# Moving the evictions of the turned probabilities, and the banks of four small steps, in a software-pipelined attention loop

## The chip, the cores and the metric

One core of a Trainium2 chip (trn2) runs the whole kernel: TensorE (PE in the profile; PEld is its weight load), VectorE (DVE), ScalarE (ACT), GpSimd (POOL), the DMA queues (SP issues most of them), SBUF and eight PSUM banks of 128 partitions by 512 fp32. The metric is device time in microseconds for one execution; lower is better.

## The reference

A latent cross-attention layer followed by a mixture-of-experts layer, both with a residual. B=32 sequences of S=112 queries (D=512) attend to L=375 context rows of 128 numbers, with H=16 heads; then 3584 tokens go to 8 of 64 experts each.

```python
x = x + xattn(layernorm(x), ctx_512, ...)
x = x + moe(layernorm(x), router_w, w1, v1, w2)      # top 8 of 64, at most 64 tokens an expert and step
# xattn
kv_rope = kv_c * cos + rotate_half(kv_c) * sin
q_r     = (q_big from hidden_q) @ W_qr ;  k_r = kv_rope @ W_kr
scores  = einsum('bhsr,bhlr->bhsl', q_r, k_r)
attn    = softmax(scores)
ctx_c   = einsum('bhsl,bld->bhsd', attn, kv_rope)
out     = (ctx_c @ w_kc_kv per head) @ Wo.T
# moe
probs = softmax(x @ router_w.T); top 8; renormalise; per expert: (silu(x w1) * (x v1)) w2, summed per token
```

## The kernel before

The weights are folded first (`fold`), then the queries of all sequences are projected to the context's 128 numbers and stored (`phead`, `pbody`, `plast`). The attention itself is the region called `loop`; behind it the positions of tokens in the experts are counted (`place`), and the experts run from weights that DMA queues bring in.

All fp32 products in the loop are made of three products of split numbers: an upper half in fp32r (names ending in h) and the rest (names ending in l), so each operand that comes out of PSUM is evicted twice: ScalarE writes the upper half, and VectorE subtracts it from the bank to write the lower half.

**The loop's unit.** 112 units (NU), each of 32 query rows with 16 heads, 512 columns in 4 blocks of 128. For unit t:

- `scores` (t, j), four blocks: three matmuls with 376 columns each (kvTh·qpTh, kvTl·qpTh, kvTh·qpTl) into a score bank. VectorE takes the negated maximum out of the bank (L896, `negmax`), ScalarE writes the exponentials (`exp`, L771, `prob`) and with them frees the bank.
- `rinv` and `norm`: VectorE's reciprocal of the row sums (L901), GpSimd's scaling of the probabilities in SBUF (L692).
- `tr` (t, c), three groups of four transposes (L1223) turn the probabilities into banks of 512 columns; ScalarE writes `probTh` (L778), VectorE `probTl` (L906). `probTh` and `probTl` have one buffer.
- `ctx`: nine matmuls (eighteen narrower ones in the 16 units that hold the end of one sequence and the start of the next) of the turned probabilities with the context rows, into bank ACC (6); `ctxsplit` evicts it (`ctxTh` L782, `ctxTl` L911).
- `out` (k, h): sixteen steps of three 512-column matmuls for a token block k of 128 rows, which is four units; four steps in each unit, into bank OUT (7); after the last, VectorE adds x (L928).
- `qsplit`: upper and lower half of the next unit's queries (ScalarE L800, GpSimd L699).

**Small steps between.** For a new sequence i: `rope` (GpSimd, L684 to L689), `kvtr` (three transposes, L1146, and its evictions L790, L921) and `kvsplit` (L786, L916): the loop's "keys". For each token block: `ln2a`, `ln2b` (layer norm; VectorE with a power on GpSimd, L671), `n2tr` (four transposes of the normed rows, L1138, evicted by L817), `logits` (four fp32 products, eight matmuls in the trace, L1269; maximum L946, exponential L822), `route` (top 8, L951 to L960, and DMAs of the rows) and `count` (one or two small matmuls, L1256 and L1259, added by L966).

**What sets the order.** `loop_steps()` writes one list of steps; every engine walks it and does its own part of each step, so the list is each engine's program order. In the list before, iteration t has scores of unit t, context of unit t-2, and, at its end, the turn of unit t-1 (`tr`, on TensorE, ScalarE and VectorE at the same place of the list). SP walks the list too: it loads the queries of the next sequence at `qsplit`, the next context rows at `rope`, and at `route` stores rows and loads x.

**Banks.** `Banks.region` gives each step a bank in the order of the list. In the loop, banks 0 to 2 rotate for `scores`, and before the change also for `kvtr`, `logits` and `count`; banks 3 to 5 rotate for `tr`; bank 6 (ACC) serves `ctx`, and before the change `n2tr` as well. A step on TensorE waits until the last user of its bank has been evicted:

```python
            elif kind in ("fa", "fo", "logits", "count"):
                put((kind, n, 0), s_bank())
...
            elif kind == "n2tr":
                put((kind, n, 0), ACC)
            elif kind == "kvtr" and loop:
                put((kind, n, 0), s_bank())
```

Of the kernel before, what the change touches and what calls it, by code (L numbers as in the profile page):

```python
# [14 lines left out]
B, S, D = 32, 112, 512  # L15
# [4 lines left out]
P = 128  # L20
# [3 lines left out]
LB = 3  # L24
# [3 lines left out]
BLK = 4  # L28
UC = BLK * P
UT = UC // H  # L30
NU = B * S // UT
# [18 lines left out]
NS, NT, T0, ACC, OUT = 3, 3, 3, 6, 7  # L50
# [10 lines left out]
def first_unit(b):  # L61
    return b * S // UT
# [6 lines left out]
def loop_steps():  # L69

    s = []
    for t in range(NU + 10):

        def block_at(lag):
            k, r = divmod(t - lag, UB)
            return k if r == 0 and 0 <= k < TB else None

        keys = [i for i in range(1, B) if first_unit(i) - 2 == t]  # L80
        summed, normed, judged, routed, ended = (block_at(lag) for lag in (9, 10, 11, 12, 13))
        k, quarter = divmod(t - 6, UB)
        s += [("rope", i) for i in keys]
        for j in range(BLK):
            if t < NU:
                s += [("scores", (t, j)), ("exp", (t, j))]
            if j == 1 and ended is not None:
                s += [("count", b) for b in range(B) if (S * b + S - 1) // P == ended]
            if j == 2 and judged is not None:
                s.append(("logits", judged))  # L90
            if j == 1 and t + 1 < NU:
                s.append(("qsplit", t + 1))
            if j == 2 and normed is not None:
                s.append(("ln2b", normed))
            if 0 <= k < TB:
                s.append(("out", (k, quarter * BLK + j)))
            if j == 2 and 0 <= t - 2 < NU:
                s.append(("ctx", t - 2))
            if j == 1 and routed is not None:
                s.append(("route", routed))  # L100
            if j == 3 and t < NU:
                s += [("rinv", t), ("norm", t)]
            if j == 3 and 0 <= t - 2 < NU:
                s.append(("ctxsplit", t - 2))
        if summed is not None:
            s.append(("ln2a", summed))
        if 0 <= t - 1 < NU:
            s += [("tr", (t - 1, c)) for c in range(LB)]
        if normed is not None:
            s.append(("n2tr", normed))  # L110
        s += [(kind, i) for i in keys for kind in ("kvtr", "kvsplit")]
    return s


# [40 lines left out]
class Banks:  # L155
# [8 lines left out]
    def region(self, name, steps, times):  # L164
        count = [0] * 8
        self.turn_s = self.turn_t = 0

        def put(key, bank):
            self.at[(name, *key)] = (bank, self.total[bank] + count[bank], bank)
            count[bank] += 1  # L170

        loop = name == "loop"

        def s_bank():
            self.turn_s += 1
            return (self.turn_s - 1) % (NS if loop else 4)

        def t_bank():
            self.turn_t += 1
            return T0 + (self.turn_t - 1) % NT if loop else 4 + (self.turn_t - 1) % 2  # L180

        for kind, n in steps:
            if kind == "scores":
                put((kind, *n), s_bank())
            elif kind in ("fa", "fo", "logits", "count"):
                put((kind, n, 0), s_bank())
            elif kind == "qr" or kind == "ntr" and name == "fold":
                put((kind, n, 0), ACC + n % 2)
            elif kind == "qp":
                for j in range(2):  # L190
                    put((kind, n, j), n % 2 * 2 + j)
            elif kind == "tr":
                put((kind, *n), t_bank())
            elif kind == "n2tr":
                put((kind, n, 0), ACC)
            elif kind == "kvtr" and loop:
                put((kind, n, 0), s_bank())
            elif kind in ("kvtr", "ntr", "fb"):
                put((kind, n, 0), t_bank())
            elif kind == "ctx":  # L200
                put((kind, n, 0), ACC)
            elif kind == "out" and n[1] == 0:
                put((kind, n[0], 0), OUT)
            elif kind == "bank":
                put((kind, *n), n[1])
        for key, (bank, n, _) in list(self.at.items()):
            if key[0] == name:
                self.at[key] = (bank, n, count[bank])
        self.start[name] = (self.total, count)
        self.total = [a + times * c for a, c in zip(self.total, count)]  # L210

    def use(self, region, it, kind, n, j=0):

        bank, before, per = self.at[(region, kind, n, j)]
        return bank, it * per + before

    def before(self, region, it, bank):

        total, count = self.start[region]
        return it * count[bank] + total[bank]  # L220
# [7 lines left out]
def attention_then_experts(nc, x, ctx, cos_t, sin_t, ident_t, steps_t, cols_t, iota_t, wquery, wkrT, woutput, routerT,  # L228
# [7 lines left out]
    plan.region("pbody", project_steps(False, False), NPP - 2)  # L236
    plan.region("plast", project_steps(False, True), 1)
    plan.region("loop", loop_steps(), 1)
    NQR = 4
    NBEG = 16  # L240
# [23 lines left out]
    with stack:  # L264
# [249 lines left out]
        def nT_at(region, n):  # L514

            return (0, n) if region == "fold" else ((n[0] + 1) % 2, n[1])
# [8 lines left out]
        def ln1_batch(region, p, n):  # L525

            if region == "fold":
                return n, n % 2
            k, i = n
            return (2 * p + k + 1) * PG + i, i % 2  # L530

        def parts(eng, region_steps):
            region_steps("phead", 0, project_steps(True, False))
            with eng.Fori(1, NPP - 1) as p:
                region_steps("pbody", p, project_steps(False, False))
            region_steps("plast", NPP - 1, project_steps(False, True))
            region_steps("loop", 0, loop_steps())
# [3 lines left out]
        def _(sp):  # L541
# [86 lines left out]
            def load_experts(p, k):  # L628
                sp.dma_start(w13s[k][:, :, :, :], w13[p]).then_inc(w13_in[k], 16)
                sp.dma_start(w2s[k][:, :, :, :], w2[p]).then_inc(w2_in[k], 16)  # L630

            loop(loop_steps())

            sp.wait_ge(count_done, B + 1)
# [117 lines left out]
        def _(act):  # L752
# [10 lines left out]
            def step(region, g, kind, n):  # L763
                if kind == "exp":
                    n, j = n
                    if j == 0 and n >= 2:
# [4 lines left out]
                    nc.scalar.activation(prob[n % 2][:, j, :], banks[bank][:, 0:L], ACT.Exp,  # L771
                                         bias=negmax[:, n % 2, j:j + 1], accum_out=rsum[:, n % 2, j:j + 1]
                                         ).then_inc(free[bank], 1)
                elif kind == "tr":
                    n, j = n
                    bank, m = plan.use(region, turn(region, g), "tr", n, j)
                    act.wait_ge(ready[bank], m + 1)
# [13 lines left out]
                elif kind == "ntr":  # L791
                    bank, m = plan.use(region, turn(region, g), "ntr", n)
                    act.wait_ge(ready[bank], m + 1)
                    u, i = nT_at(region, n)
# [80 lines left out]
        def _(dve):  # L875
            def step(region, g, kind, n):
                if kind == "ln1a":
                    b, u = ln1_batch(region, g, n)
# [8 lines left out]
                elif kind == "ln1b":  # L887
                    b, u = ln1_batch(region, g, n)
# [3 lines left out]
                elif kind == "scores":  # L892
                    n, j = n
# [4 lines left out]
                elif kind == "rinv":  # L898
                    bank, m = plan.use(region, turn(region, g), "scores", n, BLK - 1)
                    dve.wait_ge(free[bank], m + 1)  # L900
                    nc.vector.reciprocal(rinv[:, n % 2, :], rsum[:, n % 2, :]).then_inc(rinv_done, 1)  # L901
                elif kind == "tr":
                    n, j = n
                    bank, m = plan.use(region, turn(region, g), "tr", n, j)
                    dve.wait_ge(prob_upper, (n) * LB + j + 1)
# [17 lines left out]
                elif kind == "out" and n[1] == H - 1:  # L923
                    n = n[0]
# [42 lines left out]
                elif kind == "ntr":  # L967
                    b, _ = ln1_batch(region, g, n)
                    bank, m = plan.use(region, turn(region, g), "ntr", n)
                    dve.wait_ge(nT_upper, b + 1)  # L970
                    u, i = nT_at(region, n)
# [472 lines left out]
```

## Time and profile before

| | |
|---|---|
| median of three runs | 1731.61 us (1727.46 to 1732.23) |
| the profiled execution | 1740.58 us; its span 1738.8 us |
| TensorE busy, whole span | 1541.5 us, 89% |
| weight loads busy | 1214.6 us, 70% |
| VectorE, ScalarE, GpSimd busy | 928.5, 760.6, 678.8 us |
| mean granted TensorE clock | 0.955 |

The first score of the loop starts at 303.7 us and the last at 1344.2 us of the span; behind 1382 us come the placement and the experts. Times in the rows are microseconds from the start of the span. A matmul's row is longer than its slot, since matmuls overlap: two matmuls of 512 columns shown with 0.39 each start 0.23 apart.

### The profile page before, as it was taken

To read this page: it belongs to the slowest core of one execution; us is meant where nothing else is said; L and a number is where in the kernel's file an instruction comes from. 1 tells how busy PE (TensorE), PEld (TensorE's weight loads), DVE (VectorE), ACT (ScalarE), POOL (GpSimd) and SP (SyncE) were. 2 spreads that over 40 slices of the span, in tenths; PEclk is the share of its full clock that TensorE was granted. 3 is DMA by queue.
4 is the path that set the end of the run, shared out by engine and by line. 5 is a ranking of instruction groups with operands and counts; after the bars stand their busy time and mean duration, and the time that the engine had idled before them with its cause. 6 is when DMAs were issued, how large, how long until landed. Compare 5 with 4: busy or idle time off the path is not lost.

```text
span 1738.8 us, 24327 instructions
## 1 busy us (share of the span) xinstructions
PE 1541.5 (89%) x8493; PEld 1214.6 (70%) x8493; DVE 928.5 (53%) x2187; ACT 760.6 (44%) x1887; POOL 678.8 (39%) x568
## 2 busy tenths in 40 slices
PE   6899999899999999999999999999999767767776
PEld 4677777788888788888878888788888533323332
DVE  3566664666665656566566656656665522322222
ACT  2333333665555555555555655555565111111111
POOL 1000000655555545555554555555554012312222
PEclk9999999999999999999999999999999868888888
DMA  7544453221211211211111121111110269999894
GB/s 246 183 169 150 165 196 142 85 81 49 79 51 50 67 46 45 68 60 52 52 64 45 46 73 56 51 53 63 46 47 20 96 206 298 287 269 296 290 288 105
DMA packets 64679, 205.74 MB, mean 118 GB/s; under 512 B 6763, under 2 KB 28549, under 8 KB 57413
## 3 DMA queue, kind: packets, MB, share of 16 engines
q1 hardware_dynamic: 54686, 184.92, 32.1%
q0 software_dynamic: 7264, 18.09, 4.5%
q10 hardware_dynamic: 2630, 1.43, 0.3%
q8 instruction: 60, 0.98, 0.2%
q14 instruction: 39, 0.31, 0.1%
HBM read 150.52 MB, written 53.90 MB: 118 GB/s over the span
## 4 chain that ended last, share of the span: by engine, by line
PE 62%; DMA 18%; DVE 10%; ACT 6%; issue 3%; POOL 1%; POOLq 0%; SPq 0%; ACTq 0%; DVEq 0%
PE bank L1277 51%; DMA out_rows<-ysum,si 15%; PE bank L1223 4%; ACT prob L771 4%; DVE probTl L906 3%; DVE negmax L896 3%; DVE ctxTl L911 2%; DMA f_q<-in_wquery 2%; PE bank L1138 2%; ACT ctxTh L782 2%; PE bank L1269 1%; DMA xg<-n_rows,gi 1%; PE bank L1376 1%; PE bank L1202 1%; PE bank L1193 1%
## 5 line engine op out<-in xcount | busy, mean ns | idle before, releaser
L771 ACT ACTIVATE prob<-bank,negmax 128x375 f32<-128x375 f32 x448 | 256.1, 574 | 441.1 <-DVE negmax L896 437.0
L692 POOL TENSOR_TENSOR prob<-prob,rinv 128x1500 f32<-128x1500 f32 x112 | 301.1, 2688 | 252.2 <-DVE rinv L901 252.0
L896 DVE TENSOR_REDUCE negmax<-bank 128x1 f32<-128x375 f32 x448 | 232.2, 541 | 282.8 <-PE bank L1277 282.8
L699 POOL TENSOR_TENSOR qpTl<-qpf,qpTh 128x512 fp32r<-128x512 f32 (+1 forms) x128 | 146.0, 1146 | 230.2 <-ACT qpTh L800 230.2
L906 DVE TENSOR_TENSOR probTl<-bank,probTh 125x512 fp32r<-125x512 f32 x336 | 210.0, 680 | 0.7 <-ACT probTh L778 0.7
L1277 PE MATMUL bank<-kvTh,qpTh 128*128 128x376 f32 x448 | 164.5, 367 | 32.0 <-ACT prob L771 20.8
L1277 PE MATMUL bank<-w_oh,ctxTh 128*128 128x512 f32 x448 | 184.9, 413 | 1.7 <-DVE ctxTl L911 1.4
L1277 PE MATMUL bank<-w_ol,ctxTh 128*128 128x512 f32 x448 | 178.4, 398 | 0.0
L1277 PE MATMUL bank<-w_oh,ctxTl 128*128 128x512 f32 x448 | 176.7, 395 | 0.0
L778 ACT CAST probTh<-bank 125x512 fp32r<-125x512 f32 x336 | 176.4, 609 | 0.5 <-PE bank L1223 0.5
L1223 PEld LDWEIGHTS bank<-ident,prob 128*125 128x125 f32 x1344 | 164.0, 187 | 9.5
L1223 PE MATMUL bank<-ident,prob 128*125 128x128 f32 x1344 | 164.9, 272 | 0.0
L1277 PE MATMUL bank<-kvTh,qpTl 128*128 128x376 f32 x448 | 150.4, 336 | 0.0
L1277 PE MATMUL bank<-kvTl,qpTh 128*128 128x376 f32 x448 | 149.6, 334 | 0.0
L1277 PE MATMUL bank<-probTh,kvh 125*128 125x512 f32 (+1 forms) x384 | 141.1, 368 | 0.0
L1277 PE MATMUL bank<-probTl,kvh 125*128 125x512 f32 (+1 forms) x384 | 140.7, 366 | 0.0
L1277 PE MATMUL bank<-probTh,kvl 125*128 125x512 f32 (+1 forms) x384 | 140.2, 365 | 0.0
L737 POOL DMA_INDIRECT out_rows<-ysum,si x32 | 51.1, 1597 | 220.4 <-DMA out_rows<-ysum,si 188.5
L1277 PEld LDWEIGHTS bank<-kvTh,qpTh 128*128 128x128 f32 x448 | 85.1, 190 | 63.0 <-ACT prob L771 25.9
L668 POOL TENSOR_TENSOR rs<-ve,cols 112x1 f32<-112x1 f32 x32 | 18.5, 578 | 229.7 <-DVE ve L886 229.7
L1345 PE MATMUL bank<-ident,xg 128*128 128x128 f32 x128 | 27.0, 348 | 89.7 <-DMA xg<-n_rows,gi 89.7
L1376 PE MATMUL bank<-w13s,xgT 128*64 128x384 f32 x512 | 100.6, 540 | 0.8 <-issue 0.7
(150 smaller groups left out, 2882.0 us busy)
## 6 DMA issues: line engine op xcount, KB each, us to landing
w13s<-in_w SPq DMA_DIRECT2D x32, 1536.0 KB, 8.5
qp_rows<-qst SPq DMA_DIRECT2D x32, 896.0 KB, 4.2
qpf<-qp_rows SPq DMA_DIRECT2D x32, 896.0 KB, 5.7
w2s<-in_w SPq DMA_DIRECT2D x32, 768.0 KB, 10.7
f_q<-in_wquery SPq DMA_DIRECT2D x16, 544.0 KB, 4.2
n_rows<-n2w SPq DMA_DIRECT2D x28, 288.0 KB, 2.1
xs<-in_x SPq DMA_DIRECT2D x32, 224.0 KB, 4.3
x<-in_x SPq DMA_DIRECT2D x28, 256.0 KB, 2.6
```

The lines of the kernel that those rows point to most:

```text
L692: nc.gpsimd.tensor_tensor(prob[n % 2][:, :, :], prob[n % 2][:, :, :], rinv[:, n % 2, :].rearrange("s (h l) -> s h l", l=1).broadcast_to([P ...
L699: last = nc.gpsimd.tensor_tensor(by_block(qpTl[n % 2][:, c]), blocks(qpf[b % 2], q, w), by_block(qpTh[n % 2][:, c].bitcast(F32)), ALU.subt ...
L737: nc.gpsimd.indirect_dma_start(out, bass.IndirectOffsetOnAxis(ap=si[:, k % RING:k % RING + 1], axis=0), ysum[k % 2][:, :], None, compute_o ...
L771: nc.scalar.activation(prob[n % 2][:, j, :], banks[bank][:, 0:L], ACT.Exp, bias=negmax[:, n % 2, j:j + 1], accum_out=rsum[:, n % 2, j:j + ...
L778: nc.scalar.copy(probTh[:, j, :], banks[bank][0:LP, :]).then_inc(prob_upper, 1)
L782: nc.scalar.copy(ctx_place(ctxTh, n), by_block(banks[bank][:, :])).then_inc(ctx_upper, 1)
L896: nc.vector.tensor_reduce(negmax[:, n % 2, j:j + 1], banks[bank][:, 0:L], AX.X, ALU.max, negate=True).then_inc(max_done, 1)
L906: nc.vector.tensor_tensor(probTl[:, j, :], banks[bank][0:LP, :], probTh[:, j, :].bitcast(F32), ALU.subtract).then_inc(free[bank], 1)
L911: nc.vector.tensor_tensor(ctx_place(ctxTl, n), by_block(banks[bank][:, :]), ctx_place([t[:, :, :].bitcast(F32) for t in ctxTh], n), ALU.su ...
L1223: last = nc.tensor.transpose(banks[bank][0:LP, j * P:(j + 1) * P], prob[n % 2][:, j, c * LP:(c + 1) * LP], ident[:, :])
L1277: mm = nc.tensor.matmul(dst, a, b, start=first and k == 0, stop=last and k == len(todo) - 1)
L1376: last = nc.tensor.matmul(banks[bank][h, 0:2 * FF], xgT[u][:, c, h], w13s[k][:, a, c, :], start=c == 0, stop=c == DCH - 1)
```

## The change

In the list of steps (the loop has one iteration more, NU + 11):

- ScalarE's and VectorE's parts of a turn leave the place of TensorE's. They are now steps of their own, `trh` (ScalarE, L778) and `trl` (VectorE, L906). TensorE's `tr` stays at the end of iteration t. ScalarE evicts the first group there too; its second and third copies stand in the next iteration behind the first exponential. VectorE's three subtractions stand in the next iteration: one behind the first maximum, two behind the second.
- `qsplit` stands in front of the second exponential, not behind it.
- `rope` stands behind the queries' split in the middle of the iteration; `kvtr` and `kvsplit` come one iteration later (`first_unit(i) - 1` instead of `- 2`), in front of the context.
- The chain of a token block is one iteration later from its norm on: `ln2a` from the end of an iteration to the middle of the next, `ln2b` behind it in the same iteration, `n2tr`, `logits`, `route` and `count` one iteration later each, in front of the context.
- The first output step of a block stands behind the second scores instead of behind the first.
- `kvtr`, `n2tr`, `logits` and `count` take the turn banks 3 to 5; the score banks serve scores alone, ACC the context alone.

Durations, shapes, DMA sizes and counts of instructions stay.

```diff
     s = []
-    for t in range(NU + 10):
+    for t in range(NU + 11):
...
-        keys = [i for i in range(1, B) if first_unit(i) - 2 == t]
-        summed, normed, judged, routed, ended = (block_at(lag) for lag in (9, 10, 11, 12, 13))
+        ropes, keys = ([i for i in range(1, B) if first_unit(i) - ahead == t] for ahead in (2, 1))
+        normed, turned, judged, routed, ended = (block_at(lag) for lag in (10, 11, 12, 13, 14))
         k, quarter = divmod(t - 6, UB)
-        s += [("rope", i) for i in keys]
+        turned_rows = [t - 2] if 0 <= t - 2 < NU else []
         for j in range(BLK):
             if t < NU:
-                s += [("scores", (t, j)), ("exp", (t, j))]
-            if j == 1 and ended is not None:
-                s += [("count", b) for b in range(B) if (S * b + S - 1) // P == ended]
-            if j == 2 and judged is not None:
-                s.append(("logits", judged))
+                s.append(("scores", (t, j)))
             if j == 1 and t + 1 < NU:
                 s.append(("qsplit", t + 1))
-            if j == 2 and normed is not None:
+            if t < NU:
+                s.append(("exp", (t, j)))
+            if j == 0:
+                s += [("trl", (i, 0)) for i in turned_rows]
+                s += [("trh", (i, c)) for i in turned_rows for c in range(1, LB)]
+            if j == 1:
+                s += [("trl", (i, c)) for i in turned_rows for c in range(1, LB)]
+                s += [("rope", i) for i in ropes]
+                if normed is not None:
+                    s.append(("ln2a", normed))
+            if j == 3 and normed is not None:
                 s.append(("ln2b", normed))
             if 0 <= k < TB:
-                s.append(("out", (k, quarter * BLK + j)))
-            if j == 2 and 0 <= t - 2 < NU:
-                s.append(("ctx", t - 2))
-            if j == 1 and routed is not None:
-                s.append(("route", routed))
+                s += [("out", (k, quarter * BLK + i)) for i in range(BLK)
+                      if i == j and (quarter or j) or j == 1 and i == 0 and not quarter]
+            if j == 2:
+                s += [(kind, i) for i in keys for kind in ("kvtr", "kvsplit")]
+                if turned is not None:
+                    s.append(("n2tr", turned))
+                if judged is not None:
+                    s.append(("logits", judged))
+                if ended is not None:
+                    s += [("count", b) for b in range(B) if (S * b + S - 1) // P == ended]
+                if routed is not None:
+                    s.append(("route", routed))
+                s += [("ctx", i) for i in turned_rows]
             if j == 3 and t < NU:
                 s += [("rinv", t), ("norm", t)]
-            if j == 3 and 0 <= t - 2 < NU:
-                s.append(("ctxsplit", t - 2))
-        if summed is not None:
-            s.append(("ln2a", summed))
+            if j == 3:
+                s += [("ctxsplit", i) for i in turned_rows]
         if 0 <= t - 1 < NU:
             s += [("tr", (t - 1, c)) for c in range(LB)]
-        if normed is not None:
-            s.append(("n2tr", normed))
-        s += [(kind, i) for i in keys for kind in ("kvtr", "kvsplit")]
+            s.append(("trh", (t - 1, 0)))
     return s
...
-            elif kind in ("fa", "fo", "logits", "count"):
+            elif kind in ("fa", "fo"):
                 put((kind, n, 0), s_bank())
...
-            elif kind == "n2tr":
-                put((kind, n, 0), ACC)
-            elif kind == "kvtr" and loop:
-                put((kind, n, 0), s_bank())
-            elif kind in ("kvtr", "ntr", "fb"):
+            elif kind in ("kvtr", "ntr", "fb", "n2tr", "logits", "count"):
                 put((kind, n, 0), t_bank())
...
-                elif kind == "tr":
+                elif kind == "trh":
                     n, j = n
                     bank, m = plan.use(region, turn(region, g), "tr", n, j)
                     act.wait_ge(ready[bank], m + 1)
...
-                elif kind == "tr":
+                elif kind == "trl":
                     n, j = n
                     bank, m = plan.use(region, turn(region, g), "tr", n, j)
                     dve.wait_ge(prob_upper, (n) * LB + j + 1)
```

## Rows read from the trace of the kernel before

**Rows 1.** Windows: busy time of each engine, granted clock, DMA share.

```profile
core 0: us, PE busy (x) PEld busy (x) DVE busy (x) ACT busy (x) POOL busy (x), PEclk, DMA share, GB/s
550.00:650.00 100.00, 92.52 (x510) 80.44 (x509) 60.95 (x138) 55.61 (x148) 51.80 (x42) 0.98 0.17 56
750.00:850.00 100.00, 93.98 (x525) 81.76 (x526) 59.85 (x134) 56.91 (x151) 52.91 (x41) 1.00 0.17 53
```

**Rows 2.** Waits from 350 to 1340 us: total, times, longest, us.

```profile
PEld bank L1277 <- ACT prob L771: 23.6, 18, 1.4
PEld bank L1138 <- issue: 20.5, 26, 0.8
PE bank L1277 <- ACT prob L771: 19.9, 22, 1.0
PE bank L1138 <- DVE ctxTl L911: 16.3, 26, 0.6
PEld bank L1277 <- DVE kvTl L921: 12.9, 15, 1.5
PEld bank L1256 <- issue: 12.2, 10, 1.5
PEld bank L1277 <- DVE ctxTl L911: 6.6, 20, 0.3
PE bank L1277 <- DVE kvTl L921: 6.2, 6, 1.0
PE bank L1256 <- DVE kvTl L921: 5.8, 7, 0.8
PE bank L1256 <- ACT prob L771: 4.3, 3, 1.4
```

**Rows 3.** Timeline, TensorE: the first score matmuls of units 8 and 111.

```profile
359.23 0.42 PE L1277 MATMUL bank<-kvTh,qpTh 128*128 128x376 f32 x1
...
1337.45 0.42 PE L1277 MATMUL bank<-kvTh,qpTh 128*128 128x376 f32 x1
```

**Rows 4.** Timeline, TensorE: unit 56, which has none of the small steps.

```profile
813.96 0.42 PE L1277 MATMUL bank<-kvTh,qpTh 128*128 128x376 f32 x1
...
815.25 0.34 PE L1277 MATMUL bank<-kvTh,qpTh 128*128 128x376 f32 x1
...
817.69 0.39 PE L1277 MATMUL bank<-probTh,kvh 125*128 125x512 f32 x1
...
819.77 0.33 PE L1277 MATMUL bank<-kvTh,qpTh 128*128 128x376 f32 x1
...
820.99 1.47 PE L1223 MATMUL bank<-ident,prob 128*125 128x128 f32 x12
...
822.21 0.42 PE L1277 MATMUL bank<-kvTh,qpTh 128*128 128x376 f32 x1
```

**Rows 5.** Timeline, ScalarE and VectorE in unit 56.

```profile
813.85 1.58 ACT L778 CAST probTh<-bank 125x512 fp32r<-125x512 f32 x3
...
814.60 1.88 DVE L906 TENSOR_TENSOR probTl<-bank,probTh 125x512 fp32r<-125x512 f32 x3
...
817.59 0.57 ACT L771 ACTIVATE prob<-bank,negmax 128x375 f32<-128x375 f32 x1
...
818.13 0.61 ACT L800 CAST qpTh<-qpf 128x512 fp32r<-128x512 f32 x1
...
820.49 0.55 DVE L896 TENSOR_REDUCE negmax<-bank 128x1 f32<-128x375 f32 x1 [1.51 <-PE bank L1277]
```

**Rows 6.** Timeline: the small steps' weight loads, one count, one rope instruction.

```profile
803.71 0.42 PEld L1138 LDWEIGHTS bank<-ident,n2w 128*128 128x128 f32 x4 [0.79 <-issue]
...
804.10 0.36 PEld L1146 LDWEIGHTS bank<-ident,kvr 125*128 125x128 f32 x3
...
807.74 0.97 PEld L1269 LDWEIGHTS bank<-router,n2T 128*128 128x128 f32 x8 [0.41 <-issue]
...
824.03 0.19 PE L1256 MATMUL bank<-mask,moves 128*112 128x64 bf16 x1
...
826.99 1.01 POOL L689 TENSOR_TENSOR kvr<-kvr,kvin 125x384 f32<-125x384 f32 x1
```

## The prediction

> **What bounds the kernel now.** I read the share of each engine in windows of the loop first, then the waits of TensorE, then one unit in the timeline. The windows show TensorE busy for some 93 of 100 us while no other engine passes 61 [rows 1]: in the loop TensorE sets the pace, and only what stops TensorE costs time. Its waits fall into few kinds [rows 2]. The turn of the normed rows (L1138) waits 26 times for the lower half of the context (L911), since it shares bank ACC with the context. Scores wait for exponentials (L771) and for the keys' eviction (L921), counts (L1256) for the same two: all of them rotate through the three score banks. Output steps wait a little for the context's lower half.
>
> The three ways to add these up disagree. Gaps between matmuls: 19.9 + 16.3 + 6.2 + 5.8 + 4.3 = 52.5 us. Gaps between weight loads: 23.6 + 20.5 + 12.9 + 12.2 + 6.6 = 75.8 us [rows 2]. The third is the spacing of units. From unit 8 to unit 111 it is (1337.45 - 359.23) / 103 = 9.50 us [rows 3]. Unit 56, which has no small step, takes 822.21 - 813.96 = 8.25 us [rows 4] and shows no wait. The small steps are work that stays: by their weight loads 0.36 for a key turn, 0.42 for a turn of normed rows, 0.97 for logits, and under 0.19 for a count [rows 6]. Twenty-eight units hold 8 sequences and 7 token blocks, so without waits they need 28 x 8.25 + 8 x (0.36 + 0.19) + 7 x (0.42 + 0.97) = 231.0 + 4.4 + 9.7 = 245.1 us, against 28 x 9.50 = 266.0 now. The difference, 20.9 us, is 0.75 a unit and 76.9 us over 103 units. Two windows of the loop, one of them shown, have a granted clock of 0.98 of full speed: part of them ran at 1.2 instead of 2.4 GHz, which lost 2 us of 100 in each [rows 1]. Those 4 us have nothing to do with the change, so 73 are left. I take 75, between this and the weight loads' 75.8. The matmul gaps are too small because a matmul's row outlasts its slot: the turn of normed rows is shown with 16.3 / 26 = 0.63 us of gap, but its weight load stands idle 0.79 [rows 6].
>
> The Trainium skill's page Perfetto Trace Analysis, section Identifying the Most-Contended Engine, says that matmul busy time is a poor measure of the room that is left on TensorE and that the busy share of weight loads is a good one. By its rule the 52.5 would be the wrong sum and the 75.8 the better one; the unit spacing agrees with the rule here.
>
> **The change, part by part.** No instruction goes and none is added; what changes is who waits.
>
> *Banks.* With keys, normed rows, logits and counts out of the score banks and out of ACC, a score waits only for the exponential three scores earlier, and the turn of normed rows no longer for the context's eviction. All waits of [rows 2] but one kind lose their cause; that one kind, output steps behind L911 (6.6), goes as well, as the first step of a block now stands behind the second scores. Gain: up to 75.
>
> *Evictions.* Now the context of the same iteration has to wait for the last lower half, which before was written an iteration earlier. I lay out the new order on unit 56, with its first score at 0. A maximum can start 820.49 - 819.77 = 0.72 after its score's first matmul and takes 0.55; an exponential takes 0.57 (the split behind it starts 0.54 later); a copy 1.58 / 3 = 0.53, a subtraction 1.88 / 3 = 0.63 [rows 4, 5]. First maximum 0.79 to 1.34 (the first score after transposes is a little slower); first exponential 1.37 to 1.94; the first copy was made at the end of the last iteration, as it is now, so the first subtraction runs 1.34 to 1.97. Second score from 1.29, its maximum 2.01 to 2.56. Second and third copy 1.94 to 2.47 and 3.00. Second and third subtraction 2.56 to 3.19 and 3.82. The context starts at 817.69 - 813.96 = 3.73 and needs the second group a third of its 2.08 us later, at 4.42, the third at 5.11: spare 1.2 and 1.3 us. In the 16 units that hold two sequences the first piece is half as wide, and the third group is due at 3.73 + 2 x 0.35 = 4.43, with 0.6 to spare. Cost: nothing, covered by the scores and output steps ahead of the context; without that cover each 0.1 us late costs 10 us over 103 units.
>
> *The other side of it.* Second exponential behind the split's upper half (3.00 to 3.61), so to 4.2; third about 5.0; their banks are due when the next unit begins, at 8.25 and 9.5. The fourth score (5.81) needs the first exponential's bank, free at 1.94. VectorE, which before had all three subtractions in front of the next unit's first maximum, now has that maximum early, so the score banks come free earlier: this is the second reason why the waits for L771 go.
>
> *Keys, normed rows, logits, counts in front of the context.* They take 0.1 to 1.3 us of TensorE there, which gives the subtractions more room, not less. Their evictions stand behind the third maximum and exponential (about 5.0): two copies and two subtractions, taken at 0.53 and 0.63 as above, end near 6.8. With them the turn groups of the same iteration (from 820.99 - 813.96 = 7.03 on, plus the small step) reuse a bank that was freed at 6.2 or, with keys and normed rows together, at 6.8: spare 1 us or more. The next unit's keys are due at 8.25 plus the step: spare 1.5.
>
> *Rope, norm, queues.* Rope stands behind the split now, so a split never waits for it. The power of a norm then stands behind a rope in about 7 units (both fall on one iteration when a sequence starts at a unit divisible by four): four instructions of at most 1.01 [rows 6] hold VectorE's norm, the reciprocal and the context's lower half by up to 2 us, of which the next context's 1.3 of spare takes most: 2 us in all. SP walks the same list; its waits at `route` move one iteration later with their transfers, and x is needed four units later. The added iteration holds the last counts alone, at the end of a chain that waits for itself as before: 0. The first six units have no output steps and are bound by the evictions in either order: 0, between -3 and +3.
>
> Sum: 75 - 2 = 73 us off. Against the profiled execution: 1740.6 - 73 = 1667.6. That execution lies 9 us above the median of the runs (1731.6), mostly outside what is moved, so I predict the median: 1731.6 - 73 = 1658.6, 4.2% faster. About 0.3% (5 us) is what a measurement here can tell from no change.
>
> **The rivals.**
>
> *The context becomes the wait, in part.* Each step of the chain from first score to last subtraction is a hand-over between engines; six of them. If each costs 0.25 us more than I read, or the norm's instructions push it in units with block work, the third group comes late by 0.2 to 0.4 us in most units: 20 to 40 back, 1679 to 1699. For it: in the 16 two-sequence units only 0.6 is spare. Against: the durations are read with their waits. Chance 0.17.
>
> *The turn banks become the wait.* Three banks now serve turns and four more kinds. If evictions behind the third exponential end 1.5 us later than laid out, the groups of 59 units (31 keys, 28 blocks) wait 0.5 to 0.7: 30 to 41 back, 1689 to 1700. For it: ScalarE carries 5 to 6 us of a unit. Chance 0.08. The Trainium skill's page Perfetto Trace Analysis, section Matmuls, asks that independent groups rotate through different banks so that evictions overlap; here that rule counts for the score banks and against the turn banks, and no row of the kernel before shows how far.
>
> *Only the gaps shown between matmuls come back:* 52.5 - 2 = 50, 1681. Chance 0.07.
>
> *Slower: the eviction chain sets the pace.* If the last subtraction lands later than 5.11 + 0.7 = 5.8 in every unit, that is 2 us behind my layout, more than all 73 is given back; at 2.5 us behind it is 103 x 1.2 - 73 = 51 us slower, 1783. The place is the wait of the context's third group for L906. It needs the first maximum held, for instance by the context's lower half and the norm in front of it on VectorE, in every unit and not in one of four. Chance 0.05.
>
> *The waits only change their name* (scores, contexts and turns together give back just what was won): 1727 to 1737, chance 0.03.
>
> **How the numbers follow.** My forecast, a gain of 65 to 82 us (1650 to 1667), has 0.60. The range for 8 in 10 adds most of the first three rivals and a run's own spread: 1647 to 1696. Faster by over 0.3% are the forecast and the first three rivals, 0.60 + 0.17 + 0.08 + 0.07 = 0.92, less 0.01 for rivals that pile up: 0.91; within 0.3% 0.03; slower 0.06.
>
> **What would show it.** In the profile of the changed kernel the turn of normed rows has no wait for L911, scores and counts none for L921 and under 5 us for L771; units without small steps still take 8.25, those with them 8.6 to 9.7, on average 8.8; the loop's 103 units take about 905 us. A wait of L1277's context form for L906 of over 0.2 us each would show the first rival, one of L1223 for L921, L817 or L822 the second. I am wrong if units without small steps are longer than 8.4, or if what the loop wins is given back behind it, in placement or experts.

## The result, and the profile after

The changed kernel took 1658.49 us (median of 4 runs, 1654.10 to 1664.29) against 1731.65 us: a ratio of 0.9582, 95% interval 0.9554 to 0.9609. The forecast was 1658.6. The profiled execution took 1664.29 us with a span of 1662.5 us, 76.3 us under that of before (1738.8).

Windows of the kernel after, in the middle of the loop (columns as in [rows 1]):

```profile
core 0: us, PE busy (x) PEld busy (x) DVE busy (x) ACT busy (x) POOL busy (x), PEclk, DMA share, GB/s
550.00:650.00 100.00, 99.83 (x587) 89.34 (x586) 67.34 (x146) 61.47 (x161) 58.89 (x46) 1.00 0.22 70
750.00:850.00 100.00, 100.00 (x584) 89.64 (x583) 67.58 (x149) 61.17 (x160) 55.82 (x42) 1.00 0.17 56
```

TensorE has hardly a gap left in these windows. It does 584 matmuls in the second stretch, where it did 525 [rows 1], and VectorE's share rises by about the same factor, as its work is the same in less time.

TensorE's waits after, from 350 us to the first score of unit 111, and one wait of VectorE (columns as in [rows 2]: total, times, longest; L1284 is what L1277 was, L918 what L911 was):

```profile
DVE n2w L948 <- POOL rs L678: 10.5, 7, 1.5
PEld bank L1284 <- DVE ctxTl L918: 3.3, 7, 0.5
...
PE bank L1284 <- DVE ctxTl L918: 1.1, 7, 0.2
```

The first row is VectorE's. TensorE's two are the same seven waits, seen at the weight load and at the matmul. Nothing else of [rows 2] is left.

The first scores of units 8 and 111 after:

```profile
360.05 0.42 PE L1284 MATMUL bank<-kvTh,qpTh 128*128 128x376 f32 x1
...
1262.06 0.42 PE L1284 MATMUL bank<-kvTh,qpTh 128*128 128x376 f32 x1
```

902.0 us for 103 units, 8.76 each, where [rows 3] give 978.2 and 9.50: 76.2 of the 76.3 us come from here. The head of the loop and everything behind it stay the same within a microsecond or two: the first step of the placement (`base`) starts 356.1 us before the end of the span before, 354.6 after.

The new order in unit 57 of the kernel after, which has no keys, normed rows, logits or counts on TensorE ([rows 4, 5] show a like unit of before):

```profile
789.02 0.42 PE L1284 MATMUL bank<-kvTh,qpTh 128*128 128x376 f32 x1
...
789.83 0.55 DVE L903 TENSOR_REDUCE negmax<-bank 128x1 f32<-128x375 f32 x1
790.29 0.68 DVE L913 TENSOR_TENSOR probTl<-bank,probTh 125x512 fp32r<-125x512 f32 x1
...
790.47 0.57 ACT L778 ACTIVATE prob<-bank,negmax 128x375 f32<-128x375 f32 x1 [0.96 <-DVE negmax L903]
...
791.03 1.06 ACT L785 CAST probTh<-bank 125x512 fp32r<-125x512 f32 x2
...
791.64 1.29 DVE L913 TENSOR_TENSOR probTl<-bank,probTh 125x512 fp32r<-125x512 f32 x2
...
792.77 0.39 PE L1284 MATMUL bank<-probTh,kvh 125*128 125x512 f32 x1
...
797.29 0.42 PE L1284 MATMUL bank<-kvTh,qpTh 128*128 128x376 f32 x1
```

With the first score at 0: first maximum at 0.81 (laid out: 0.79), exponential 1.45 (1.37), last subtraction over at 3.91 (3.82), context from 3.75 (3.73). The third group was due at 5.11 by the layout, so 1.2 us were to spare. The unit takes 8.27.

### The profile page after: what moved, and what is told of

The parts are those of the page before. It is cut to its first block, busy times and chain, and to the rows that moved or that the text cites. A ratio compares the mean times of both kernels' runs of the same rounds, so it can differ in the third digit from the quotient of the medians.

```text
span 1662.5 us, 24355 instructions
## 1 busy us (share of the span) xinstructions
PE 1520.5 (91%) x8493; PEld 1212.8 (73%) x8493; DVE 938.1 (56%) x2187; ACT 761.9 (46%) x1887; POOL 679.8 (41%) x568
## 4 chain that ended last, share of the span: by engine, by line
PE 72%; DMA 18%; DVE 4%; ACT 2%; issue 2%; POOL 0%; POOLq 0%; SPq 0%; ACTq 0%; DVEq 0%
PE bank L1284 56%; DMA out_rows<-ysum,si 15%; PE bank L1230 8%; DMA f_q<-in_wquery 2%; PE bank L1145 2%; PE bank L1276 1%; ACT prob L778 1%; DMA xg<-n_rows,gi 1%; PE bank L1383 1%; DVE negmax L903 1%; DVE probTl L913 1%; PE bank L1209 1%; PE bank L1200 1%; PE bank L1189 1%; DVE ctxTl L918 0%
## 5 line engine op out<-in xcount | busy, mean ns | idle before, releaser
L778 ACT ACTIVATE prob<-bank,negmax 128x375 f32<-128x375 f32 x448 | 259.4, 579 | 358.9 <-DVE negmax L903 357.0
L903 DVE TENSOR_REDUCE negmax<-bank 128x1 f32<-128x375 f32 x448 | 243.5, 544 | 160.4 <-PE bank L1284 149.3
L913 DVE TENSOR_TENSOR probTl<-bank,probTh 125x512 fp32r<-125x512 f32 x336 | 220.4, 684 | 13.3 <-ACT probTh L785 9.9
L785 ACT CAST probTh<-bank 125x512 fp32r<-125x512 f32 x336 | 185.9, 591 | 0.5 <-PE bank L1230 0.5
L1284 PE MATMUL bank<-w_oh,ctxTh 128*128 128x512 f32 x448 | 178.9, 399 | 2.7 <-DVE ctxTl L918 2.7
L1284 PE MATMUL bank<-w_ol,ctxTh 128*128 128x512 f32 x448 | 178.0, 397 | 0.0
L1284 PE MATMUL bank<-w_oh,ctxTl 128*128 128x512 f32 x448 | 176.6, 394 | 0.0
L1284 PE MATMUL bank<-kvTh,qpTh 128*128 128x376 f32 x448 | 159.9, 357 | 2.1 <-POOL qpTl L706 1.2
L1284 PE MATMUL bank<-probTh,kvh 125*128 125x512 f32 (+1 forms) x384 | 148.7, 387 | 4.0 <-DVE probTl L913 4.0
L1284 PE MATMUL bank<-kvTh,qpTl 128*128 128x376 f32 x448 | 149.7, 334 | 0.0
L1284 PE MATMUL bank<-kvTl,qpTh 128*128 128x376 f32 x448 | 148.7, 332 | 0.0
L1284 PE MATMUL bank<-probTh,kvl 125*128 125x512 f32 (+1 forms) x384 | 140.7, 366 | 0.0
L1284 PE MATMUL bank<-probTl,kvh 125*128 125x512 f32 (+1 forms) x384 | 140.4, 366 | 0.0
L1284 PE MATMUL bank<-nTh,wq_rh 128*128 128x448 f32 x256 | 99.7, 389 | 1.2 <-DVE wq_rl L1011 1.2
```

Of the source, the lines that this page charges most:

```text
L785: nc.scalar.copy(probTh[:, j, :], banks[bank][0:LP, :]).then_inc(prob_upper, 1)
L903: nc.vector.tensor_reduce(negmax[:, n % 2, j:j + 1], banks[bank][:, 0:L], AX.X, ALU.max, negate=True).then_inc(max_done, 1)
L913: nc.vector.tensor_tensor(probTl[:, j, :], banks[bank][0:LP, :], probTh[:, j, :].bitcast(F32), ALU.subtract).then_inc(free[bank], 1)
L1284: mm = nc.tensor.matmul(dst, a, b, start=first and k == 0, stop=last and k == len(todo) - 1)
```

## The experiments

Two theories stood: that the small steps' place and banks carry the gain, and that the new place of the evictions does. All times below are medians beside the kernel before on the same chip; "loop" is first score of unit 8 to that of unit 111 in the profiled execution, 978.2 us before and 902.0 after. Line numbers shift a little from kernel to kernel; each text says which step a line is. Where the row of a weight load names only `issue`, the row of the matmul behind it names what released it.

**Evictions back at the turn, everything else as after.**

```diff
-            if j == 0:
-                s += [("trl", (i, 0)) for i in turned_rows]
-                s += [("trh", (i, c)) for i in turned_rows for c in range(1, LB)]
             if j == 1:
-                s += [("trl", (i, c)) for i in turned_rows for c in range(1, LB)]
...
-            s.append(("trh", (t - 1, 0)))
+            s += [(kind, (t - 1, c)) for c in range(LB) for kind in ("trh", "trl")]
```

> The kernel after with ScalarE's and VectorE's evictions of the turned probabilities back at the end of the iteration, behind the turns, where the kernel before had them; everything else as after. My theory: with keys, logits and counts out of the score banks, a score is due late enough for the old evictions too (units without small steps ran 8.25 us before as well), so 1656 to 1668 us. Rival, the eviction between maxima and exponentials carries the gain: the waits for exponentials (23.6 us) are back, 1680 to 1690 us.

1659.21 us, ratio 0.9576 (0.9542 to 0.9609); loop 903.8 us. No score waits for an exponential; the only waits of TensorE in the loop are the seven of after, a little longer:

```profile
PEld bank L1280 <- DVE ctxTl L914: 5.6, 7, 0.9
```

So the eviction between maxima and exponentials, which the change is named after, is worth 1.8 us of the loop's 76 once the rest is done. Over the whole kernel not even that is seen: the two ratios agree within their intervals, and from the first score to unit 8 this kernel takes 54.0 us where the kernel after takes 56.1.

**The evictions alone, on the kernel before.**

```diff
+            if j == 0 and 0 <= t - 2 < NU:
+                s += [("trl", (t - 2, 0))] + [("trh", (t - 2, c)) for c in range(1, LB)]
+            if j == 1 and 0 <= t - 2 < NU:
+                s += [("trl", (t - 2, c)) for c in range(1, LB)]
...
             s += [("tr", (t - 1, c)) for c in range(LB)]
+            s.append(("trh", (t - 1, 0)))
```

> The kernel before with nothing but the evictions of the turned probabilities moved as in the kernel after. My theory: the first exponential is over at 1.9 us of a unit instead of 3.8, so the scores that wait 1.1 us for its bank in units with a count no longer do, and the keys' eviction is no longer behind three subtractions: 35 to 50 us of the 76 come back; the 26 waits of normed rows for the context's bank (20.5 us) stay: 1680 to 1697 us. Rival, the evictions carry all of it: below 1670; rival, they carry nothing without the banks: over 1720.

1717.96 us, ratio 0.9906 (0.987 to 0.9943): less than I expected, and near the rival's 1720. Loop 958.3, so 20 us come back there; 7 are lost in the first eight units (62.7 us from the first score to unit 8, 55.5 before). Six of these have no output steps to cover the later evictions, but so it is in the kernel after, which takes 56.1; the cause of the 7 is open. Waits from 350 us to unit 111:

```profile
PEld bank L1143 <- issue: 20.8, 26, 0.9
...
PEld bank L1282 <- DVE probTl L911: 12.3, 16, 0.8
PEld bank L1282 <- ACT prob L776: 9.9, 11, 1.5
```

L1143 is the turn of the normed rows, whose wait stays as expected. The score waits for exponentials fall from 23.6 [rows 2] to 9.9, but 16 contexts now wait for the turned lower half. They are not the two-sequence units that the first rival pointed at, though there are 16 of those too. Each wait lies in the unit right behind a key's turn, as in unit 9, which begins at 371.29:

```profile
372.07 0.55 DVE L926 TENSOR_TENSOR kvTl<-bank,kvTh 128x375 fp32r<-128x375 f32 x1 [0.38 <-ACT kvTh L795]
372.53 1.34 DVE L921 TENSOR_TENSOR kvl<-kvr,kvh 125x384 fp32r<-125x384 f32 x1
373.80 0.53 DVE L901 TENSOR_REDUCE negmax<-bank 128x1 f32<-128x375 f32 x1
```

In the order of before, VectorE evicts the key ahead of the unit's first maximum, which starts 2.51 us after the first score, and the subtractions follow it. In the kernel after, the keys stand in front of the context, the first maximum starts at 0.81, and no context waits in this stretch.

**The small steps alone, on the kernel before:** keys, normed rows, logits, counts and route in front of the context, on turn banks, one iteration later.

```diff
+            if j == 2:
+                s += [(kind, i) for i in keys for kind in ("kvtr", "kvsplit")]
+                if turned is not None:
+                    s.append(("n2tr", turned))
...
             if j == 2 and 0 <= t - 2 < NU:
                 s.append(("ctx", t - 2))
...
+            elif kind in ("kvtr", "ntr", "fb", "n2tr", "logits", "count"):
                 put((kind, n, 0), t_bank())
```

> The kernel before with nothing but keys, normed rows, logits, counts and route moved in front of the context and onto the turn banks (and one iteration later); the evictions at the turn, the split, the rope, the norm and the first output step as before. My theory now: this part alone carries the gain; only the waits of the first output step for the context's lower half (22 of 0.2 us) and some behind rope and norm stay: 1660 to 1672 us. Rival, it takes the later norm, the earlier split or the moved output step as well: 1680 us and more.

1673.06 us, ratio 0.9664 (0.9624 to 0.9704), a microsecond above what I expected; loop 916.5, so 62 of the 76 us. What is left, up to unit 111:

```profile
PEld bank L1274 <- DVE ctxTl L908: 15.6, 26, 1.4
...
PEld bank L1220 <- DVE kvTl L918: 2.9, 3, 1.0
```

The first row is the first output steps of token blocks behind the context's lower half. The kernel with the evictions at the turn, which differs from this one by the moved first output step, the later norm and rope and the earlier split, has 7 of these 26 waits left; which of the four moves does it was not tried one by one. The second row is three turns that wait for a key's eviction on their shared bank: the forecast rival of the turn banks, in three units.

**The banks alone,** with the order of before (only the lines of `Banks.region` changed).

> The order of steps of the kernel before, the banks of the kernel after (keys, normed rows, logits, counts on the turn banks). My theory: the banks alone do not do it, as the turns of keys and of normed rows stand right behind the turns of the probabilities and then ask for the bank of the first turned group, which VectorE frees only some 1.3 us later (first lower half over at 815.28 in the kernel before, the turns over at 813.96). 28 + 31 such waits of 1.3 to 1.4 us add about 80 us and take the place of the 20.5 us of waits for the context; score waits for keys and counts (23.6 + 12.9 + 12.2 us) shrink. Net between no change and slower: 1720 to 1755 us. Rival, banks alone carry the gain: 1655 to 1675 us.

1743.82 us, ratio 1.0076 (1.0044 to 1.0107): slower by 0.8%, as expected. (The profiled execution is the lowest of ten, 1735.62 us, and its loop took 980.6.) Score waits are gone, and the turns of keys (L1142) and normed rows (L1134) wait for the turned lower half in their place:

```profile
PEld bank L1142 <- issue: 37.7, 29, 2.4
PEld bank L1134 <- issue: 36.0, 26, 1.4
PE bank L1142 <- DVE probTl L902: 32.9, 22, 2.2
PE bank L1134 <- DVE probTl L902: 31.8, 26, 1.2
```

**The order alone,** with the banks of before.

> The order of steps of the kernel after, the banks of the kernel before (keys, logits, counts on the score banks, normed rows on the context's bank). My theory: score banks are free in time even when shared, since the first exponential is over at 1.9 us and keys and logits are evicted by 6.2; but the context now waits until the turned normed rows, just in front of it in the same bank, are copied out (behind the third exponential, about 5.5 us against a start at 4.1): 28 waits of some 1.4 us, 39 us in all, so 1690 to 1705 us. Rival, the order alone carries the gain: 1655 to 1664 us.

1710.98 us, ratio 0.9891 (0.9839 to 0.9943), 6 us above the expected range. The wait stands where it was expected, the context behind the copy of the turned normed rows in its own bank; each is 1.8 us instead of 1.4:

```profile
PEld bank L1288 <- ACT n2T L828: 45.1, 25, 2.6
```

**One wait alone:** on the kernel before, the turn of the normed rows in front of the context and on a turn bank; logits, route and counts follow one iteration later.

```diff
+            if j == 2 and turned is not None:
+                s.append(("n2tr", turned))
             if j == 2 and 0 <= t - 2 < NU:
                 s.append(("ctx", t - 2))
...
-        if normed is not None:
-            s.append(("n2tr", normed))
...
-            elif kind == "n2tr":
-                put((kind, n, 0), ACC)
...
+            elif kind in ("kvtr", "ntr", "fb", "n2tr"):
```

> The kernel before with nothing but the turn of the normed rows moved in front of the next context and onto a turn bank; logits, route and counts one iteration later as a consequence. My theory: the 26 waits of 0.79 us for the context's lower half go and nothing takes their place: 18 to 22 us, 1709 to 1714 us. Rival, the wait only changes its name (the turn bank's eviction): no change, 1728 to 1735 us.

1761.37 us, ratio 1.0171 (1.0119 to 1.0223): slower by 30 us, which neither theory had. The 26 waits (20.5 us) are gone, but the steps that stay on the score banks now wait for exponentials far more (up to unit 111; L1267 logits, L1254 counts):

```profile
PEld bank L1275 <- ACT prob L769: 39.7, 22, 2.2
...
PEld bank L1267 <- issue: 26.7, 25, 1.3
PEld bank L1254 <- issue: 20.5, 9, 2.6
```

Before they were 23.6 and, for counts, 12.2 [rows 2]; logits had 2.9. Logits and counts had moved one unit, and each came into a unit where the first exponential, which frees the bank they take, ends later. It ends 2.4 us after the first score in the units that held the logits before (behind the pause of the normed rows' turn), and 3.6 in those that hold them now; 3.6 in the units that held the counts, and 4.6 in those that hold them now, where the sum and the norm of the block stand on VectorE ahead of the first maximum (medians over units 8 to 110). The other part is TensorE's clock (last section): by the clocks shown there, an estimated half of the 34 us by which the loop is longer (1012.0 against 978.2).

**Less to spare:** in the kernel after, the second and third subtraction behind the third maximum.

```diff
             if j == 1:
-                s += [("trl", (i, c)) for i in turned_rows for c in range(1, LB)]
...
             if j == 2:
+                s += [("trl", (i, c)) for i in turned_rows for c in range(1, LB)]
```

> The kernel after with the second and third subtraction behind the third maximum instead of in front of it. By my layout of the unit the third maximum ends at 3.85 us, the two subtractions at 4.48 and 5.11, just when a full context wants the third group (5.11); the first pieces of the 16 two-sequence units are 0.7 late. Expected: 10 to 20 us back, 1668 to 1680 us, and waits of the context for the lower half in those 16 units and, short, in units with block work. Rival, each hand-over costs 0.2 us more than I laid out: 0.4 us in all 103 units on top, 1700 us and more.

1679.67 us, ratio 0.9688 (0.9647 to 0.9729), within the expected range; loop 922.7. The waits up to unit 111 lie half at contexts and half at counts (L1263), logits (L1276) and keys, whose turn bank is freed later, a place that I had not named. Of the 48 waits at contexts 18 are in two-sequence units:

```profile
PEld bank L1284 <- DVE probTl L913: 12.2, 48, 0.4
PEld bank L1263 <- issue: 6.0, 9, 0.8
...
PEld bank L1276 <- issue: 4.1, 8, 0.5
```

In unit 57 the last subtraction is over at 4.98 instead of 3.91. So 1.1 us later costs 21 us: a first point towards the slower rival, which needed 2 us and more.

**Better than after, first try:** the power ahead of the rope, and evictions at the turn in the first iterations.

```diff
+FIRST = 5
...
+        late_rows = turned_rows if t > FIRST else []
...
-                s += [("rope", i) for i in ropes]
                 if normed is not None:
                     s.append(("ln2a", normed))
+                s += [("rope", i) for i in ropes]
...
+            if t + 1 <= FIRST:
+                s += [("trl", (t - 1, 0))] + [(kind, (t - 1, c)) for c in range(1, LB) for kind in ("trh", "trl")]
```

> The kernel after with two edits: the norm's power ahead of the rope on GpSimd, and in the first iterations, which have no output steps, the evictions at the turn as before. My theory: the 7 waits of the output steps for the context's lower half (0.32 us each and 0.1 behind) go, 2 to 3 us, and the contexts of units 2 to 5, which wait 1 to 1.7 us each, give back 2 to 4 us: 4 to 7 us under the kernel after, ratio 0.954 to 0.956. Rival: the first units are bound by the evictions in any order, 2 to 3 us only.

1653.78 us, ratio 0.9549 (0.9512 to 0.9587), with the kernel after on the same chip at 1657.87 (0.9579, 0.9546 to 0.9613):

> The kernel after, as a yardstick on the chip of these runs: 1654 to 1664 us, ratio 0.958.

VectorE's wait for the power is gone, but the seven waits of TensorE are still there, unchanged. The first units gave 2 us (54.1 us from the first score to unit 8, 56.1 after), which is the rival's size; the intervals of the two ratios overlap. So the power behind the rope was not their cause.

**Second try:** the route ahead of the keys' evictions instead. `FIRST` stays, the rope goes back.

```diff
             if j == 2:
+                if routed is not None:
+                    s.append(("route", routed))
                 s += [(kind, i) for i in keys for kind in ("kvtr", "kvsplit")]
...
-                if routed is not None:
-                    s.append(("route", routed))
                 s += [("ctx", i) for i in turned_rows]
```

> The kernel after with the route's seven small VectorE steps ahead of the keys' evictions (where VectorE waits 1.09 us for ScalarE's copy anyway) and, in the first iterations, the evictions at the turn. The power is behind the rope again. My theory now: the 7 waits of output steps for the context's lower half come from keys and route standing in front of the fourth maximum of the unit before, not from the rope; they go, 3 us, and the first units give 2 us: 1650 to 1656 us, ratio 0.952 to 0.957, and no such wait in the trace. Rival, the power behind the rope is the cause after all: the 7 waits are still there.

1650.75 us, ratio 0.9535 (0.9503 to 0.9567), the lowest median of all; loop 899.1, and no wait of TensorE in it. VectorE and the late output step in units 13 and 14 of the kernel after:

```profile
408.52 0.55 DVE L928 TENSOR_TENSOR kvTl<-bank,kvTh 128x375 fp32r<-128x375 f32 x1 [1.09 <-ACT kvTh L797]
...
409.45 0.22 DVE L958 MAX8 e<-ex 128x8 f32<-128x64 f32 x1
...
410.60 0.54 DVE L903 TENSOR_REDUCE negmax<-bank 128x1 f32<-128x375 f32 x1
...
412.34 0.69 DVE L918 TENSOR_TENSOR ctxTl<-bank,ctxTh 128x512 fp32r<-128x512 f32 x1 [0.30 <-ACT ctxTh L789]
...
413.09 0.50 PE L1284 MATMUL bank<-w_oh,ctxTh 128*128 128x512 f32 x1 [0.16 <-DVE ctxTl L918]
```

VectorE idles 1.09 us for the key's copy, then does keys and route, and only then the fourth maximum. The same steps in this experiment (unit 13 starts 3.4 us earlier here):

```profile
403.97 0.22 DVE L964 MAX8 e<-ex 128x8 f32<-128x64 f32 x1
...
405.14 0.55 DVE L934 TENSOR_TENSOR kvTl<-bank,kvTh 128x375 fp32r<-128x375 f32 x1
...
406.54 0.55 DVE L909 TENSOR_REDUCE negmax<-bank 128x1 f32<-128x375 f32 x1 [0.39 <-PE bank L1290]
```

The route fills the idle time, and the maximum waits for TensorE again. Against the kernel after, the traces give 2.9 us in the loop and 2.7 in the first units; the intervals of the two ratios overlap.

## Why the prediction was right, point by point

- *TensorE sets the pace, and its waits are the room.* Right: 76.2 us came back in the 103 units, where the spacing of units gave 76.9. The mean unit is 8.76 (8.8 forecast), a unit without small steps 8.27 in the median before and after (8.25), one with them 8.4 to 9.5 (8.6 to 9.7).
- *The three sums.* The gaps between matmuls, 52.5 us, were too small. That the gaps between weight loads, 75.8, met the result is luck: two rows of the same view of the kernel before were left out of that sum:

```profile
PEld bank L1277 <- issue: 5.8, 4, 1.4
PEld bank L1269 <- issue: 2.9, 7, 0.4
```

With them it is 84.5. The spacing of units was the sound one. Busy shares give the room as well; from unit 8 to unit 111, before and after:

```profile
359.23:1337.45 978.22, 924.35 (x5213) 805.66 (x5212) 603.91 (x1346) 558.49 (x1465) 522.29 (x392) 1.00 0.18 56
360.05:1262.06 902.01, 900.87 (x5210) 804.15 (x5208) 612.64 (x1343) 558.49 (x1463) 521.47 (x392) 1.00 0.19 61
```

Matmuls were busy 94.5% of the time before and 99.9% after, weight loads 82.4% and 89.2%: 1 - 82.4 / 89.2 is 7.6%, and the loop became 7.8% shorter. The Trainium skill's page Perfetto Trace Analysis, section Identifying the Most-Contended Engine, calls the busy share of matmuls a poor measure of TensorE's headroom and that of weight loads a good one. The trace agrees, with 89.2 and not 100 as the share when hardly a wait is left.
- *Banks.* The waits went as forecast, but not through the banks alone: banks without the new places are slower (1.0076), the whole new order without the banks keeps 45 us of waits. New places and banks of the small steps together, without anything else, give 62 of the 76 us.
- *Evictions at no cost.* Right: the layout held within 0.1 us and no context waits. What I called the second reason for the shorter score waits is one on the kernel before (23.6 to 9.9 us), but nothing is left for it to do in the kernel after (1.8 us).
- *The clock: wrong.* I set 4 us of half-speed clock aside as having nothing to do with the change. The kernel after has none of it in units 8 to 111. It came with the waits (last section), so those 4 us were part of the room. The room was 79 us by the second better kernel, whose loop has no wait of TensorE (978.2 - 899.1); 76.9 was 2 too small, and taking 4 off made it worse.
- *The power behind a rope: wrong in mechanism.* The seven waits of VectorE are there (10.5 us) and cost TensorE nothing: with the power ahead of the rope TensorE's seven waits stayed. Those are from keys and route in front of the fourth maximum, and stand at the first output step, not at the context. Their price, 2.9 us (902.0 - 899.1), was near the 2 that I took, by luck, as it was for another wait.
- *First units 0, between -3 and +3.* 55.5 us before, 56.1 after. The contexts there do wait for L913, at 323.36 for 1.04 us by the matmul's row; other waits went in return.
- *Nothing behind the loop.* Right within 1.5 us between these two executions. Over all the executions profiled here, the stretch from the first score of unit 111 to the end took 389 to 403 us (400.4 and 403.4 in two executions of the kernel after), so part of a difference of some us between medians need not come from the loop.
- *Rivals.* Contexts and turn banks do wait in kernels with part of the change, though the context's wait came from keys ahead of the first maximum and not from slower hand-overs; with all of the change both are covered. Two errors of 3 us cancelled in the number: the loop gave 76.2 and not 73, in part because of the clock, and the medians lie only 73.2 apart where the profiled executions lie 76.3 apart. That 1658.6 met 1658.49 so closely is luck.

## What to carry to other kernels

Where the engine that sets the pace waits for banks, place and bank go together: put a small step where the bank it takes has long been evicted, in front of work that does not need the same evictor soon. Take a single wait away and the next may take more than it gave (here +30 us), so test the parts in combination. Lay out one clean unit by hand from the rows; where the layout left 1 us to spare, the move cost nothing here, and where it left none, it cost 21 us.

## What the runs showed of the hardware

In the loops of these runs TensorE's clock fell only behind waits. Windows of the kernel before around one of its two half-speed stretches in the loop (columns as in [rows 1]):

```profile
628.00:632.00 4.00, 4.00 (x29) 3.74 (x28) 2.78 (x6) 2.79 (x8) 2.97 (x3) 1.00 0.43 133
632.00:636.00 4.00, 1.75 (x11) 1.26 (x10) 3.49 (x8) 2.26 (x6) 1.75 (x2) 1.00 0.24 67
636.00:640.00 4.00, 4.00 (x13) 3.35 (x13) 0.77 (x2) 1.49 (x6) 1.65 (x3) 0.57 0.35 83
```

TensorE was busy 1.75 of 4 us, at full clock, while two counts waited; then it was busy all the time with a granted clock of 0.57, mostly at 1.2 instead of 2.4 GHz, and did 13 matmuls in 4 us where it did 29 in the first window. Five of the kernels have such stretches between unit 8 and unit 111, 21 in all, and each begins right behind waits of TensorE. The kernel after, the one with evictions at the turn, the one with later subtractions, the one with the small steps alone and both better ones have none. The one with the normed rows' turn moved alone, whose counts wait up to 2.6 us, has most of them, 13:

```profile
350.00:1366.00 1016.00, 946.44 (x5233) 818.59 (x5231) 609.58 (x1345) 552.33 (x1469) 522.71 (x393) 0.98 0.17 54
```

0.98 over 1016 us is some 20 us of time lost to the clock on top of the waits, against about 4 before. The Trainium skill's page TensorE: Matmul & The Clock Gate tells, under A second HAM failure mode: psum-queue depth-cycling, of short idle times between groups of matmuls that make the clock go back and forth (HAM is its name for the unit that sets the clock). These rows agree in that a wait is paid a second time; here it is single longer waits. Not every long wait was followed by a slower clock: the kernel with the small steps alone has waits of up to 1.4 us and no slower clock in the loop. What decides was not tried.
